# Routing of a two-pass mixture of experts: weight halves as products on TensorE, one-hots shared out anew, rows' low halves on GpSimd, and products whose result is not read at the head of both token passes

## The edit

- ident is loaded ahead of x. The small tables live in one place for both layers (`ExpertRows`), with b1T and the scales; layer 1 loads none of them.
- TensorE starts both token passes with products of ident with itself, 16 in layer 0 and 10 in layer 1, into `ps_i`; nobody reads them.
- The layer norm's factor is multiplied by 4096, so the high half is a copy (L706), and the low half a plain difference, which GpSimd makes (`g_.tensor_tensor`); the logits are scaled back in the instruction that adds the bias.
- In layer 0 the bound of W1 and W2 is the root of the sum of squares of a partition, by ScalarE after the token pass; it takes the place of the two maxima on VectorE. The scales are formed after the counting.
- A weight chunk's high half is one ScalarE instruction. Its low half is a sum in PSUM of two products on TensorE, (scale times ident) times raw in f32 and (minus ident) times high in f16, copied out by ScalarE. Four chunks go ahead of the one-hots on TensorE, twelve stand between them, one ahead of each fourth.
- Low one-hots by ScalarE: n%8 in (1, 4, 6), in layer 0 only those over 48 (6 of 64), in layer 1 all (24 of 64). VectorE makes the others. HOT is 16.

```diff
@@ ExpertRows, Experts
+        self.small = [...]          # b1T, b2, wg, bg, order, tri, iota, iota_e, token, scales
+        self.small_loaded = core.sem("small_loaded")
-    KEPT = 18
+    KEPT = 16
@@ Core.load
+        sp.dma_start(self.ident[:], self.consts["ident"]).then_inc(self.ident_loaded, 16)
         for b in range(BATCHES):
...
-        sp.dma_start(self.ident[:], self.consts["ident"]).then_inc(self.ident_loaded, 16)
@@ Core.ln_stats
-        chain.link(v.tensor_scalar(half, half, -0.5, 1.5, ALU.mult, ALU.add))
+        chain.link(v.tensor_scalar(half, half, -0.5 * scale, 1.5 * scale, ALU.mult, ALU.add))
@@ Preparation
-    def pool_lows(self, pool):        # 16 subtractions on GpSimd
-    def dve_most1(self, dve):
-    def dve_most2(self, dve):
-    def act_scale(self, act):
+    def act_bounds(self, act):
+        s, w = self.nc.scalar, self.w
+        act.wait_ge(self.w1_loaded, 16)
+        s.activation(w.w1[:].rearrange("p e n h -> p (e n h)")[:, 0:w.E * w.H], self.raw1[:].rearrange("p e h -> p (e h)"),
+                     ACT.Square, accum_out=self.most[:, 0:1]).then_inc(self.squared, 1)
+        act.wait_ge(self.w2_loaded, 16 * w.E)
+        s.activation(w.w2[:].rearrange("p e n c d -> p (e n c d)")[:, 0:w.E * w.H], self.raw2[:].rearrange("p e c d -> p (e c d)"),
+                     ACT.Square, accum_out=self.most[:, 1:2]).then_inc(self.squared, 1)
+        act.wait_ge(self.squared, 2)
+        s.activation(self.most[:, 0:2], self.most[:, 0:2], ACT.Sqrt).then_inc(self.most_ready, 2)
+    def act_halves(self, act, ps):
+        s, sc = self.nc.scalar, self.w.scales
+        act.wait_ge(self.scales_ready, 1)
+        for k in range(2):
+            s.mul(self.spread_scale[:, k, :], self.core.ident[:], sc[:, 3 + k:4 + k]).then_inc(self.spread_scale_ready, 1)
+        for i in range(2 * self.w.E + 2):
+            if i < 2 * self.w.E:
+                k, raw, high, low = self.chunk(i)
+                s.mul(high, raw, sc[:, 3 + k:4 + k]).then_inc(self.high_ready, 1)
+            if i >= 2:
+                act.wait_ge(self.low_made, i - 1)
+                s.copy(self.chunk(i - 2)[3], ps[:, i % 2, :]).then_inc(self.low_ready, 1)
+    def pe_low(self, pe, i, ps):
+        ...
+        pe.wait_ge(self.high_ready, i + 1)
+        if i >= 2:
+            pe.wait_ge(self.low_ready, i - 1)
+        t.matmul(ps[:, i % 2, :], self.spread_scale[:, k, :], raw, start=True, stop=False)
+        t.matmul(ps[:, i % 2, :], self.less16[:], high, start=False, stop=True).then_inc(self.low_made, 1)
@@ moe_ffn
-    HOT = 8
-    by_act = [n for n in range(2 * TILES) if n % 2]
+    HOT = 16
+    by_act = [n for n in range(2 * TILES) if n % 8 in (1, 4, 6) and (layer or n > 48)]
@@ gpsimd
-                    if prep:
-                        prep.pool_lows(pool)
+                    for g in range(GROUPS):
+                        tiles = slice(g * GROUP, (g + 1) * GROUP)
+                        pool.wait_ge(high_ready, g + 1)
+                        g_.tensor_tensor(y16[:, tiles, 1, :], y[:, g % YR], y16[:, tiles, 0, :], ALU.subtract).then_inc(low_ready, 1)
@@ sync, layer 1
-                        w.load_small(sp)
@@ vector
-                        low_rows(g)
                         take_logits(g)
-                        if prep and g == 2:
-                            prep.dve_most1(dve)
-                        if prep and g == 5:
-                            prep.dve_most2(dve)
...
-                    if prep:                      # was after pick(1)
-                        prep.dve_peaks(dve, link)
...
                     link(v.tensor_tensor(run, runs[:, 1, FRONT:], flat(both[:]), ALU.subtract))
+                    if prep:
+                        prep.dve_peaks(dve, link)
                     dve.wait_ge(counted, 1)
@@ tensor
+                    pe.wait_ge(core.ident_loaded, 16)
+                    for n in range(10 if layer else 16):
+                        t.matmul(ps_i[:, 0:P], core.ident[:], core.ident[:], start=True, stop=True)
...
-                    if prep:
-                        prep.pe_peaks(pe)
                     pe.wait_ge(last_ready, 1)
...
+                    if prep:
+                        prep.pe_peaks(pe)
+                        pe.wait_ge(yT_ready, GROUPS)
+                        for i in range(4):
+                            prep.pe_low(pe, i, ps_y)
                     for n in range(2 * TILES):
+                        if prep and n % 4 == 3 and n < 48:
+                            prep.pe_low(pe, 4 + n // 4, ps_y)
@@ scalar
+                        prep.act_less(act)        # minus ident in f16
-                        s.mul(y16[:, g * GROUP:(g + 1) * GROUP, 0, :], y[:, g % YR], w.Y_SCALE).then_inc(high_ready, 1)
+                        s.copy(y16[:, g * GROUP:(g + 1) * GROUP, 0, :], y[:, g % YR]).then_inc(high_ready, 1)
...
+                    if prep:
+                        prep.act_bounds(act)
+                        s.activation(core.warm[:], core.minus_half[:, 0:1], ACT.Exp).then_inc(core.passed, 1)
                     act.wait_ge(gap_ready, 1)
                     s.activation(gap[:, 1], gap[:, 0], ACT.Exp).then_inc(exp_ready, 1)
                     if prep:
-                        prep.act_scale(act)
+                        prep.act_halves(act, ps_y)
```

More of the change, by code:

```diff
@@ L185, in __init__ @@
         self.fetched = [core.sem(f"fetched{i}") for i in range(GRING)]
-        self.kept = (nc.dram_tensor("kept_w1", (P, E, 2, H), F16), nc.dram_tensor("kept_w2", (P, E, 2, Experts.HC, D), F16),
-                     nc.dram_tensor("kept_b1T", (P, E * Experts.HC), F32), nc.dram_tensor("kept_scales", (P, 8), F32))
+        E, HC = Experts.E, Experts.HC
+        self.small = [core.ctx.enter_context(nc.sbuf_tensor(f"experts_{name}", shape, dt)) for name, shape, dt in (
+            ("b1T", [P, E * HC], F32), ("b2", [P, E, D], F32), ("wg", [P, E], F32), ("bg", [P, E], F32), ("order", [P, E], F32),
+            ("tri", [P, 2, P], F16), ("iota", [P, P], F16), ("iota_e", [P, 2, WORDS * 8], F32), ("token", [P, TILES], F32),
+            ("scales", [P, 8], F32))]
+        self.small_loaded = core.sem("small_loaded")
+        self.kept = (nc.dram_tensor("kept_w1", (P, E, 2, H), F16), nc.dram_tensor("kept_w2", (P, E, 2, HC, D), F16))
 class Experts:
@@ L208, in __init__ @@
         self.w2 = sb("w2", [P, self.E, 2, self.HC, D], F16)
[L209 to L219, removed]
+        self.small = shared.small
+        self.b1T, self.b2_all, self.wg, self.bg_all, self.order, self.tri, self.iota, self.iota_e, self.token, self.scales = self.small
+        self.small_loaded = shared.small_loaded
         self.saved = core.sem(f"experts_saved{self.layer}")
@@ L234, in part @@
     def part(self, n):
[L236 to L239, removed]
+        w1, w2 = (x.ap() for x in self.kept)
+        e = n // 2
         return (w1[:, e], self.w1[:, e]) if n % 2 == 0 else (w2[:, e], self.w2[:, e])
@@ L399, in dve_peaks, with chunk @@
         v.tensor_tensor(sc[:, 7:8], sc[:, 1:2], sc[:, 2:3], ALU.mult).then_inc(self.scales_ready, 1)
-    def act_scale(self, act):
-        s, w, sc = self.nc.scalar, self.w, self.w.scales
-        act.wait_ge(self.scales_ready, 1)
-        for e in range(w.E):
-            s.mul(self.raw1[:, e], self.raw1[:, e], sc[:, 3:4]).then_inc(self.scaled, 1)
-            s.mul(self.raw2[:, e], self.raw2[:, e], sc[:, 4:5]).then_inc(self.scaled, 1)
-            act.wait_ge(self.scaled, 2 * e + 1)
-            s.copy(w.w1[:, e, 0, :], self.raw1[:, e]).then_inc(self.high_ready, 1)
-            act.wait_ge(self.scaled, 2 * e + 2)
-            s.copy(w.w2[:, e, 0], self.raw2[:, e]).then_inc(self.high_ready, 1)
+    def chunk(self, i):
+        w, e = self.w, i // 2
+        if i % 2 == 0:
+            return 0, self.raw1[:, e], w.w1[:, e, 0, :], w.w1[:, e, 1, :]
+        return 1, self.raw2[:, e].rearrange("p c d -> p (c d)"), w.w2[:, e, 0].rearrange("p c d -> p (c d)"), w.w2[:, e, 1].rearrange("p c d -> p (c d)")
@@ new lines, in pe_low @@
+    def pe_low(self, pe, i, ps):
+        t = self.nc.tensor
+        k, raw, high, low = self.chunk(i)
+        pe.wait_ge(self.less_ready, 1)
+        pe.wait_ge(self.spread_scale_ready, k + 1)
+        pe.wait_ge(self.high_ready, i + 1)
[3 more added lines that the diff above has]
+        t.matmul(ps[:, i % 2, :], self.less16[:], high, start=False, stop=True).then_inc(self.low_made, 1)
@@ L538, in _ @@
                         core.first_counts(dve)
[L539 removed]
+                    core.ln_stats(dve, chain, var_ready, rstd_ready, w.Y_SCALE)
                     def normalize(g):
```

37 lines of the change are left out of this document (13 added, 24 removed).

## What the kernel has to compute

```python
x = x + 0.5 * moe(layernorm(x), Wg, bg, W1, b1, W2, b2)      # "ffn1" in the kernel
x = x + attn0(layernorm(x), ...)                             # "ssm": a state-space block
x = x + 0.5 * moe(layernorm(x), Wg, bg, W1, b1, W2, b2)      # "ffn2", the same weights
x = x + 0.5 * lora_moe(...); x = x + attn1(...); x = x + 0.5 * lora_moe(...)   # "l1"

def moe(y, Wg, bg, W1, b1, W2, b2):     # D = 128, H = 512, E = 8 experts, top K = 2
    gates = softmax(y @ Wg + bg)
    mask = one_hot(top_k(gates, 2)).sum(-2)
    g = gates * mask; g = g / max(sum(|g|), 1e-12)
    h = gelu(einsum('btd,edh->bteh', y, W1) + b1)
    eo = einsum('bteh,ehd->bted', h, W2) + b2
    return einsum('bte,bted->btd', g, eo)
```

## The kernel as it stood

| | us |
|---|---|
| median of three executions | 1486.47 |
| the profiled execution, its own time | 1483.24 |
| its span in the trace | 1481.4 |
| busy: PE, DVE, ACT, POOL | 1144.0, 1138.1, 816.1, 660.5 |
| routing block of layer 0, from the span's start to the last instruction of VectorE | 92.9 |
| routing block of layer 1, likewise | 721.4 to 786.1 |

### Profiler output for the unedited kernel

How to read it: one execution, slowest core, us unless ns; L and a number is a source line. 1 busy time by engine, 2 the same in 40 slices (tenths; PEclk the granted TensorE clock), 3 DMA queues, 4 the chain that set the end, 5 groups by cost and what they waited for, 6 DMA issues and landing times. The chain is left out here.

```text
span 1481.4 us, 32973 instructions
## 1 busy us (share of the span) xinstructions
PE 1144.0 (77%) x11344; PEld 732.7 (49%) x11344; DVE 1138.1 (77%) x2551; ACT 816.1 (55%) x1538; POOL 660.5 (45%) x857
## 2 busy tenths in 40 slices
PE   4159993598988879888546996348988898998894
PEld 4139981355545445554435996344443444443333
DVE  7959983788887897899585997567868877877643
ACT  3578872645335325411246885017877676778881
POOL 0566634564674674356026664542432431421100
PEclk9999995698889989999557998557999999999996
DMA  9005451000000000000421333000000000000000
GB/s 274 15 25 169 127 75 32 22 9 1 22 10 2 17 14 2 2 2 1 141 73 52 90 93 57 24 14 5 12 23 1 16 22 8 15 9 8 2 15 8
DMA packets 57444, 55.84 MB, mean 38 GB/s; under 512 B 11354, under 2 KB 46084, under 8 KB 57284
## 3 DMA queue, kind: packets, MB, share of 16 engines
q1 hardware_dynamic: 48196, 35.10, 7.7%
q0 software_dynamic: 9088, 18.63, 5.7%
HBM read 32.97 MB, written 20.73 MB: 36 GB/s over the span
## 5 line engine op out<-in xcount | busy, mean ns | idle before, releaser
L2120 ACT ACTIVATE l_probs<-l_ps 128x1024 f32<-128x1024 f32 (+1 forms) x320 | 288.0, 946 | 106.1 <-PE l_ps L2006 104.1
L764 POOL DMA_INDIRECT ffn_yg<-y_rows,ffn_index x156 | 156.1, 1000 | 75.7 <-PE ffn_ps_t L779 38.9
L2025 PE MATMUL l_ps<-l_probs,l_vs 128*32 128x512 f32 (+3 forms) x1536 | 165.1, 519 | 29.2 <-DVE l_oTs L2353 16.4
L847 ACT ACTIVATE ffn_hT<-ffn_ps_h,experts_b1T,experts_scales 128x256 f32<-128x256 f32 x312 | 151.1, 563 | 25.9 <-PE ffn_ps_h L794 24.9
L267 POOL DMA_INDIRECT combine_og<-o_rows,combine_place x128 | 140.0, 1094 | 53.7 <-issue 31.7
L1290 PE MATMUL ssm_ps<-ssm_X,ssm_near 32*32 32x256 f32 x2048 | 137.2, 419 | 1.6 <-DVE ssm_Y L1733 1.6
L2344 DVE TENSOR_TENSOR l_probs<-l_probs,last_tri 128x256 f32<-128x256 f32 x256 | 102.0, 437 | 39.2 <-ACT l_probs L2120 37.7
L2006 PE MATMUL l_ps<-l_qkT 32*128 32x512 f16 (+3 forms) x768 | 110.1, 338 | 17.7 <-ACT l_probs L2120 15.6
L872 DVE SCALAR_TENSOR_TENSOR ffn_h<-ffn_hT,experts_scales,ffn_h 128x512 f16<-128x512 f32 x156 | 117.2, 752 | 5.5
L810 PE MATMUL ffn_ps_o<-experts_w,ffn_h 128*128 x624 | 112.0, 219 | 2.0 <-DVE ffn_h L872 2.0
L1532 POOL TENSOR_TENSOR ssm_u_out<-ssm_ysum,ssm_zx 128x256 f32<-128x256 f32 x32 | 69.0, 2157 | 98.6 <-DVE ssm_ysum L1744 98.5
(11 more groups left out here) (344 smaller groups left out, 2932.0 us busy)
## 6 DMA issues: line engine op xcount, KB each, us to landing
o_rows<-ffn_out_sb SPq DMA_DIRECT2D x78, 128.0 KB
y_rows<-ffn_y SPq DMA_DIRECT2D x8, 512.0 KB, 3.7
kept_w<-experts_w SPq DMA_DIRECT2D x16, 256.0 KB
experts_w<-kept_w SPq DMA_DIRECT2D x16, 256.0 KB, 5.8
ffn_yg<-y_rows,ffn_index POOLq DMA_INDIRECT x156
x_res<-in_L_attn_x SPq DMA_DIRECT2D x4, 512.0 KB, 6.1
prep_raw<-in_L_ffn_W SPq DMA_DIRECT2D x1, 2048.0 KB, 10.7
prep_raw<-in_L_ffn_W SPq DMA_DIRECT2D x8, 256.0 KB, 6.5
```

The costliest lines, as they stand in the source:

```text
L764: g_.indirect_dma_start(yg[:, i % RING, j].rearrange("p n d -> p (n d)"), None, w.y_rows.ap(), bass.IndirectOffsetOnAxis(ap=index[:, n:n + ...
L847: s.activation(hT[:, i % 2, c, :], ps_h[:, i % 2, c, :], ACT.Gelu, bias=w.b1T[:, bass.ds(e * HC + c, 1)], scale=SC[:, 6:7]).then_inc(h_rea ...
L2025: ins = t_.matmul(ps_o[VP * h:VP * h + VP, q0 % H:q0 % H + width], vs[:, s % 2, kb, h, :], probs[:, n % PSLOTS, i, at:at + width], start=( ...
L2120: s_.activation(probs[:, w % PSLOTS, i:i + n, 0:width], ps_s[w % 2][:, i:i + n, 0:width], ACT.Exp, scale=SCALE / (UNIT * UNIT)).then_inc(S ...
```

## A guess before measuring

Routing blocks were taken as bound by TensorE (token pass), VectorE (chain) and ScalarE (one-hots). Layer 0's -12.4 and layer 1's -6.2 took the profiled 1483.24 to 1464.6; with the median 3.2 above, 1467.9 us, range 1461 to 1477.

## Measured

The kernel now needs 1.7% less time.

The changed kernel took 1461.48 us in the median of four runs (1459.27 to 1463.64), the kernel before, beside it, 1486.16 (four runs, 1483.11 to 1488.17). The ratio is 0.983, its 95% interval 0.982 to 0.985. The forecast was 1467.9, in a range of 1461 to 1477. The profiled execution took 1459.27 us against 1483.24, so 24.0 less; the forecast's sum was 18.6 less.

A forecast was written before the change was run, and what follows sets the result against it.

The forecast's parts named there:

- Layer 0, the pass: Layer 0's token pass: without two maxima on VectorE it becomes layer 1's, 25.3 to 20.5 us, -4.8.
- Layer 0, the start: Before layer 0's first turn: ident ahead of x is one more issue before the statistics, +0.3 us, between 0 and 1.7.
- Layer 0, the chain: Layer 0's chain after the pass: GpSimd's 16 weight subtractions leave, scales and a turn come in, 29.7 to 17.9 us, -11.8.
- The rival of late bounds (D): Sums of squares end too late, or VectorE's one-hots cost more beside GpSimd: +2 and +2.7, 1472.6 us; chance 0.12.
- Layer 0, the one-hots: Layer 0's one-hots: ScalarE and TensorE also work through 16 weight chunks, 20.6 to 24.5 us, +3.9.
- rival C: Layer 0's one-hots: clock stays at 1.2 GHz, TensorE's chunks become the bound, +21.0 us, 1488.9; chance 0.05.
- GpSimd beside the pass: Token passes: GpSimd's subtractions and VectorE as one queue, 2.5 us a group under TensorE's 2.56; cost 0, up to +0.5 a group.
- rival B: Token passes: turns at the VectorE and GpSimd lock make TensorE wait, 0.4 us in 16 groups, 1474.3 us; chance 0.13.
- rival A: Token passes: products ahead keep the clock full through them, -3.0 us a pass, 1462.6 us; chance 0.10.
- -0.7 forecast: Layer 1's pass: first groups go faster if the products raise the clock, -0.7 us, between 0 and -3.
- Layer 1, the start: Layer 1's first turn: no wait for small tables, the ten products late next at 4.3 us; -2.8 us.
- Layer 1, the one-hots: Layer 1's one-hots: shared anew, VectorE the bound with 83 instructions, 20.6 to 17.9 us, -2.7 (0 to -3.8).

The follow-up runs named there:

- e8: The kernel before with only layer 1's one-hots shared anew (ScalarE 24 instead of 32) and 16 buffers instead of 8; 1481.23 us, ratio 0.997.
- e11: The changed kernel itself run once more, nothing altered; 1467.50 us, ratio 0.986.
- e3: The changed kernel with the weights' low halves made by GpSimd again, from rows ScalarE scaled in place, without TensorE products for them; 1477.85 us, ratio 0.993.
- e12: e10 with the rows' low halves on GpSimd and three unread products ahead of each turn instead of one; 1458.72 us, ratio 0.978.
- e10: e9 with one more unread product ahead of each turn but the first; 1453.88 us, ratio 0.978.
- e6: The changed kernel (rows' low halves on GpSimd) with 52 unread products in layer 0 instead of 16; 1461.55 us, ratio 0.982.
- e5: The changed kernel with rows' low halves on VectorE and 52 unread products in layer 0 instead of 16; 1457.11 us, ratio 0.980.
- e9: e5 with three layer 0 one-hots on ScalarE instead of six, the bias turned between the 30th and 31st of 52 products; 1457.00 us, ratio 0.981.
- e1: The changed kernel without the unread products in both layers; 1462.45 us, ratio 0.983.
- e4: The changed kernel with layer 1 loading the small tables once more and its first turn waiting for them; 1466.10 us, ratio 0.986.
- e7: The changed kernel with three one-hots of layer 0 on ScalarE instead of six, VectorE making the other three; 1465.81 us, ratio 0.985.
- e2: The changed kernel with the rows' low halves made by VectorE and none by GpSimd; 1462.73 us, ratio 0.983.

## Afterwards

### Why the prediction was right, and where its sizes were off

**Layer 0, the pass (-4.8).** Right: 25.27 to 20.53, -4.7. That the record's 1.00 was to be read as half clock was right too; the changed kernel's record says 0.50 for the same work in the same time.

**Layer 0, the start (+0.3).** +1.0 in the two profiles compared. ident on SyncE's queue ahead of x moved the first normalization from 14.79 to 15.77, and that, not a table, now releases the first turn. The size is less sure: e8, whose layer 0 starts as the kernel before, has 14.70 and its first turn, waiting for a table, at 16.64; e11 has 15.54 and 16.78. So it is 0.1 to 1.0, and the bound of 1.7 held.

**Layer 0, the chain (-11.8).** Right: 17.9 us, first one-hot at 55.40. The bounds were there at 42.2, TensorE asked for them at 46.0; no small VectorE instruction of the chain is long any more. The rival of late bounds (D) had its condition refuted by these rows:

```profile
37.53 0.42 DVE L590 TENSOR_REDUCE ffn_best<-ffn_logits 128x32 f32<-128x256 f32 x1
41.97 0.20 ACT L376 ACTIVATE prep_most<-prep_most 128x2 f32<-128x2 f32 x1
46.05 0.37 PE L361 MATMUL prep_ps<-ident,prep_most 128*3 128x128 f32 x1
48.77 0.16 DVE L391 TENSOR_TENSOR experts_scales<-experts_scales 128x1 f32<-128x1 f32 x1
55.40 0.25 DVE L648 TENSOR_SCALAR ffn_hot_low<-experts_iota,ffn_low_digit 128x128 f16<-128x128 f16 x1
```

e3 gives 8.3 of the 11.9 us back by moving the subtractions back to GpSimd. The other 3.5 no run takes apart: e3's subtractions start 13.3 us into the chain (9.6 in the kernel before), and its scales come after the counting.

**Layer 0, the one-hots (+3.9).** The sign was right and the size off by 2.5: the stretch took 22.0 us, +1.4 on the 20.6 before. The clock rose after two chunks, as assumed: rival C was refuted. But the steady period was 1.30 us, not 1.5, and there were twelve. Rows of the first chunk, the fourth, and one of the steady ones:

```profile
50.41 2.04 PE L426 MATMUL ffn_ps_y<-prep_raw,prep_spread_scale 128*128 128x512 f32 x2 [2.65 <-ACT experts_w L413]
56.07 1.02 PE L426 MATMUL ffn_ps_y<-prep_raw,prep_spread_scale 128*128 128x512 f32 x2
71.36 0.31 PE L710 MATMUL ffn_ps_i<-ffn_hot_high,ffn_hot_low 128*128 128x78 f16 x4
71.50 1.10 PE L426 MATMUL ffn_ps_y<-prep_raw,prep_spread_scale 128*128 128x512 f32 x2
72.44 0.38 PE L427 MATMUL ffn_ps_y<-experts_w,prep_less 128*128 128x512 f16 x1
72.65 0.23 PE L710 MATMUL ffn_ps_i<-ffn_hot_high,ffn_hot_low 128*128 128x78 f16 x2
```

Starts tell what each one takes of the pipeline: f32 product 0.94, f16 product 0.21, four one-hots 0.14. I had 1.0, 0.22 and 0.3; the last was half of a busy mean (10.41 us for 64) that counted each instruction's own latency, alone among waits. 12 x 0.2 = 2.4 is the whole miss. Both lists are full there: between 58.0 and 71.5 TensorE and VectorE are busy all of the 13.5 us, so shorter chunks alone would have won little. ScalarE's end was nearly as forecast (six one-hots in 3.6 us, 3.9 forecast).

**GpSimd beside the pass (0).** The sum was nearly right, in layer 1 by luck. In layer 0, at half clock, TensorE's 2.5 us a group hid the 2.0 us that VectorE needs beside a subtraction. In layer 1 the lock did cost TensorE 1.36 us, as rival B has it, while the full clock of the first two groups gave back as much, as rival A has it: -0.7 forecast, +0.3 measured. Neither rival came true, because each undid the other. "I count the two as one queue, 2.5 us a group" was too dear: e12 has 1.97, as three of the four normalizations run ahead of the subtraction and one is held. With the clock full, rival A would have had 17.5 us for a pass (3.0 off 20.5), and e12 took 16.35. The Trainium skill ("SBUF — State Buffer", Who interferes with whom) says that the later of the two to issue is blocked until the first is through; the trace agrees: the normalization that starts 0.06 us behind a subtraction of 1.16 us takes 1.18 where the three ahead of it take 0.33 each (e12, from 22.22), so the four take 1.95 instead of 1.11.

**The clock in the passes.** In no profile here did the clock rise within a pass that was at half clock (TensorE busy 20.23 of 20.50 us at 0.50). A pass that entered at full clock kept it in layer 0 of e10 (1.00 for 13.3 us) and of e12, with products in its waits, and lost it without them (e6 at 19.4, e5 at 21.4, e9 at 24.7). Whether the filled wait or the product itself keeps it is not shown: no run fills the waits with anything else.

**Layer 1, the start (-2.8).** Right size (-3.05), wrong reason: I had the products late next, at 4.3 us. e1 has the first turn at the same moment without them; late next is VectorE's statistics and first normalization. e4 shows that the tables were the whole of it.

**Layer 1, the one-hots (-2.7).** -3.56 from first maximum to list. VectorE is the bound (16.59 of 17.00 us), as forecast, at 85 instructions in 17.00, 0.20 each and not 0.22. e8 has the same 3.56 with nothing else changed but the 16 buffers.

**The sum.** Forecast -12.4 and -6.2, measured -14.2 and -6.3. Of the 6.4 us by which the median lies under the forecast, these are 1.9; 3.5 lay outside the routing (0.7 and 2.8), and 1.0 is that the median was 2.2 above the profiled execution and not 3.2. The changed kernel's own median went from 1461.5 to 1467.5 between two sets of runs, so the second set, which is on the forecast, says no more for it than the first did against it. By the first set the time lies outside the range that the forecast gave itself (1464 to 1471) and nearest to rival A's 1462.6, but not by A's mechanism: the clock did not stay full through the passes. It is there because the chunks were cheaper than forecast and because 3.5 us fell outside what was forecast.

### What to carry to other kernels

Price a step by the distance between the starts of instructions in a full stretch, not by their busy mean among waits. Where two engines share a lock, moving work from one to the other frees the first only if it had slack to give: here 0.69 us of VectorE's work became 0.84 us in which it is held (1.95 - 1.11), which costs where TensorE is at full clock and nothing where it is at half. Unread products for the clock were worth their place here only where they ran up to the first real instruction and stood in the waits after it. Ahead of a gap, as in layer 0 of the changed kernel, they were worth nothing; with one more ahead of each turn, the two routing blocks lost 6.2 us (e9 to e10).

### What the runs showed of the hardware

Sums of squares of 4096 elements on ScalarE took 3.62 us, 0.9 ns an element, and 0.19 us to read the sum. The moments at which the clock rises and falls differ between profiles of the same code (layer 1: 710.5 and 713.9 in the changed kernel, 709.5 and 716.3 in e7, whose block starts within 0.1 us of it). And two unchanged stretches, of 615.1 to 622.3 and 693.8 to 701.1 us, vary by 7 us each, while the routing blocks of one code agree to 0.6, so that a change of 1 to 3 us (e7, e2) is seen in its stretch and not in five runs' median.
